# Graph attention on one core: eight of the sixteen regrouping transfers of a pair issued by ScalarE instead of SyncE

## The chip, the core and the metric

The kernel runs on one core of one Trainium2 chip. The metric is the device time of one execution in microseconds. The core has five engines that run side by side and meet only through semaphores: TensorE (PE in the profile), VectorE (DVE), ScalarE (ACT), GpSimd (POOL) and SyncE (SP). In the kernel before, SyncE issues every transfer.

## The reference

The inputs are x (8 batches, 1024 tokens, 256 channels), a row-normalised adjacency matrix for each batch (1024 by 1024), and the weights of one attention layer with 8 heads of 32 channels. All is float32.

```python
q, k, v = (x @ W.T + b, split into 8 heads of 32)
logits = jnp.einsum('bhqd,bhkd->bhqk', q, k) / np.sqrt(DK)
logits = logits + jnp.log(jnp.clip(adj, ADJ_MIN, None))[:, None, :, :]
attn = jax.nn.softmax(logits, axis=-1)
out = jnp.einsum('bhqk,bhkd->bhqd', attn, v)
out = layer_norm(x + (out @ Wo.T + bo), gamma, beta)
```

## The kernel before

The work is cut into 32 pairs. A pair `g` is two tiles of 128 query rows, and four pairs make a batch (`PPB` is 4; `i` is the pair's place in its batch, 0 to 3). A pair has sixteen units, one for each of the 8 heads and 2 tiles, in the order `ORDER`; a unit is a block of 128 queries by 1024 keys. Each engine has its own program that goes through steps `j` = 0 to 15, one per unit, and runs ahead or behind the others as the semaphores allow.

For unit `j`: TensorE makes the scores (line 534), three units ahead of its step. VectorE adds the log of the adjacency and takes the row maximum (`logits`, line 833), also three steps ahead: at step `j` it does unit `j + 3`. ScalarE takes the exponential and the row sum (`exponential`, line 714), two steps ahead: at step `j` it does unit `j + 2`; the row sum is read out by a second small instruction of the same line. Then the probabilities have to be transposed so that the keys lie on the partitions:

- Twelve units are transposed by TensorE in two halves (line 563) into a ring of three PSUM banks, and copied to `probs_T` by ScalarE (line 767; 20 halves in a pair) or VectorE (line 900; 4 halves, `VECTOR_TAKES_A`).
- Four units (heads 4 and 5, steps 0, 3, 6 and 9) are transposed by VectorE in blocks of 32 by 32 (`turn`, line 848) into `turned_probs`. Such a transpose leaves each block in its own group of 32 partitions, so sixteen transfers from SBUF to SBUF, 128 KB each, put them in place in `probs_T` of heads 4 to 7: source group `i` of four by destination group `gr` of four (`regroup`, line 331).

The sixteen transfers of a pair wait for two things: that TensorE has used up the values of the pair before (`pv_done`), and that the fourth `turn`, of step 9, is done (`turned_ready`). All of them count up one semaphore, `regrouped`. It is waited for in two places of the next pair: VectorE at step 0, since `turn(g + 1, 0)` overwrites `turned_probs` (line 847), and TensorE at step 2, where the product of probabilities and values of heads 4 to 7 begins (line 574 and line 592, `PV_PREV`).

SyncE's program is one written order, which is the order in its queue. For a pair it is, around the regrouping: loads for the next pair (`load_q_early`, lines 304 and 306, behind the scores of unit 11), in the last pair of a batch also keys of the next batch (`load_k`, line 296, three of 1 MB each before the regrouping and one behind it), then `regroup(g, 0)` and `regroup(g, 1)` (eight transfers), the load of an adjacency tile (line 319, behind `logits` of unit 13), `regroup(g, 2)` and `regroup(g, 3)` (eight transfers), the store of a projection for the next batch (lines 339 and 374), the load of `x_bo` (line 440), another adjacency tile, `load_q_late` (line 310).

ScalarE's program for a step: at step 12 the log of an adjacency tile (line 708), then `exponential`, at step 12 of pairs 1 and 3 of a batch `split_x` (line 681), then the copies out of the ring. In steps 0, 6 and 9 it also evacuates a projection (line 696).

Of the kernel before, what the change touches and what calls it, by code (L numbers as in the profile page):

```python
# [12 lines left out]
DK = D // H  # L13
# [21 lines left out]
QUADS = 2  # L35
# [9 lines left out]
GROUPS = P // DK  # L45
# [5 lines left out]
TURNED_HEADS = (4, 5)  # L51
TURNED_UNITS = QT * len(TURNED_HEADS)
# [16 lines left out]
RESID_STEPS = (9, 9)  # L69
STATS_STEPS = (10, 11)  # L70
VECTOR_TAKES_A = (4, 5, 11, 12)


def unit(j):

    return ORDER[j]
# [56 lines left out]
def graph_attention(nc, x, xT, adj, wqT, wkT, wvT, woT, bq, bk, bv, bo, gamma, beta, out):  # L133
# [10 lines left out]
    with ExitStack() as ctx:  # L144
# [26 lines left out]
        turned_probs = sb("turned_probs", [P, GROUPS, len(TURNED_HEADS), KT, QT, DK])  # L171
# [25 lines left out]
        probs_T = [sb(f"probs_T{q}", [P, QH, KT, PAIR]) for q in range(QUADS)]  # L197
# [38 lines left out]
        turned_ready = sem("turned_ready")  # L236
        regrouped = sem("regrouped")
        inv_ready = sem("inv_ready")
        inv_widened = sem("inv_widened")
        pv_done = sem("pv_done")  # L240
# [23 lines left out]

        REGROUPS = 16 * GROUPS * GROUPS

        block = ctx.enter_context(nc.Block())


        @block.sync  # L270
        def _(sp):
# [45 lines left out]
            def load_adj(n):  # L317

                sp.dma_start(adj_log[n % ADJ_SLOTS][:], adj_rows[n * P:(n + 1) * P, :]).then_inc(adj_loaded[n % ADJ_SLOTS], 16)

            def regroup(g, i):

                if i == 0:
                    if g > 0:

                        sp.wait_ge(pv_done, QUADS * g)
                    sp.wait_ge(turned_ready, TURNED_UNITS * (g + 1))
                placed = probs_T[1][:, 0:len(TURNED_HEADS)].rearrange("p h k q -> p (h k q)").rearrange(
                    "p (i n) -> p i n", i=GROUPS)
                for gr in range(GROUPS):  # L330
                    sp.dma_start(placed[gr * DK:(gr + 1) * DK, i, :],  # L331
                                 turned_probs[i * DK:(i + 1) * DK, gr].rearrange("p h k t r -> p (h k t r)")
                                 ).then_inc(regrouped, 16)

            def store_parts(o, m, tokens, parts, sem):

# [46 lines left out]
            def attend(g, b, i, has_prev, has_cur, has_next, projecting):  # L383
                if not has_cur:
                    store_out(g - 2)
                    store_out(g - 1)
                    return
                last_of_batch = i == PPB - 1
                if g >= 2:
                    store_out(g - 2)  # L390
                if projecting and i == 0:

                    sp.wait_ge(x_lo_ready, HALVES * (b + 1) + 1)
                    load_x(x_raw, b + 1, 1)
                if i == 2 and b + 2 < B:

                    sp.wait_ge(x_lo_ready, HALVES * (b + 2))
                    load_x(x_raw, b + 2, 0)
                if i == 0 and has_prev:
                    wait_stored(b, (0, 0))  # L400

                    sp.wait_ge(pv_done, QUADS * g - 1)
                    load_v(0, b)
                if projecting:
                    store_projection(g, b, i, 0)
                if last_of_batch and has_next:

                    wait_stored(b, (STORES[-1] + STORES[2], STORES[-1] + STORES[1]))

                    sp.wait_ge(scores_ready, UNITS * g + 8)  # L410
                    load_k(0, b + 1)
                if i == 0 and has_prev:

                    sp.wait_ge(pv_done, QUADS * g)
                    load_v(1, b)
                if last_of_batch and has_next:
                    sp.wait_ge(scores_ready, UNITS * g + 10)
                    load_k(2, b + 1)
                if projecting:
                    store_projection(g, b, i, 1)  # L420
                if has_next:

                    sp.wait_ge(scores_ready, UNITS * g + QUAD_LAST[0] + 1)
                    load_q_early(g + 1)
                    if last_of_batch:
                        load_k(1, b + 1)
                regroup(g, 0)
                regroup(g, 1)
                if 2 * g + 3 < QT * PAIRS:

                    sp.wait_ge(logits_ready, UNITS * g + 14)
                    load_adj(2 * g + 3)
                regroup(g, 2)
                regroup(g, 3)
                if projecting:
                    store_projection(g, b, i, 2)
                if has_prev:

                    sp.wait_ge(resid_ready, QT * g)
                sp.dma_start(x_bo[:], x_rows[bass.ds(g * PAIR, PAIR), :]  # L440
                             .rearrange("(s p) d -> p s d", p=P)).then_inc(x_loaded, 16)
                if 2 * g + 4 < QT * PAIRS:

                    sp.wait_ge(logits_ready, UNITS * g + UNITS)
                    load_adj(2 * g + 4)
                if has_next:

                    sp.wait_ge(scores_ready, UNITS * g + UNITS)
                    load_q_late(g + 1)
                    if last_of_batch:  # L450
                        load_k(3, b + 1)
# [215 lines left out]
        def _(act):  # L667
# [42 lines left out]
            def exponential(g, j):  # L710

                head, t = unit(j)
                act.wait_ge(logits_ready, UNITS * g + j + 1)
                nc.scalar.activation(neg_logits[j % LSLOTS][:], neg_logits[j % LSLOTS][:], ACT.Exp,  # L714
                                     bias=neg_max[j % LSLOTS][:], scale=-1.0,
                                     accum_out=row_sum[head // QH][g % 2][:, t, head % QH:head % QH + 1]
                                     ).then_inc(probs_ready, 1)
# [10 lines left out]
            def attend(g, b, i, has_prev, has_cur, has_next, projecting):  # L728
                for j in range(UNITS):
                    if has_cur and j == LOG_STEP:  # L730
                        log_adjacency(g, 1)
                    if has_next and j == LOG_NEXT_STEP:
                        log_adjacency(g + 1, 0)
                    if has_cur:
                        if j + EXP_AHEAD < UNITS:
                            exponential(g, j + EXP_AHEAD)
                        elif has_next:
                            exponential(g + 1, j + EXP_AHEAD - UNITS)
                        head, t = unit(j)
                        if j == 0 and not has_prev:  # L740

                            act.wait_ge(first_stored, 16 * 16)
                        if j in QUAD_FIRST and has_prev:

                            act.wait_ge(pv_done, QUADS * g + QUAD_FIRST.index(j) - 1)
                    if j == SPLIT_STEP and projecting and i == 1:
                        split_x(x_raw, b + 1, 1)
                    if j == SPLIT_STEP and i == 3 and b + 2 < B:
                        split_x(x_raw, b + 2, 0)
                    for half in range(2):  # L750
                        if half == 1 and j == INV_STEPS[1] and has_prev:
                            copy_inverse(g - 1, 1)
                        if half == 1 and j == INV_STEPS[0] and has_cur:
                            copy_inverse(g, 0)
                        if half == 1 and j in PROJ_STEPS and projecting:
                            n = PROJ_STEPS.index(j)
                            h, o = i // 2, OUTS_PAIR * (i % 2) + n
                            if o < 4:
                                if not (isinstance(b, int) and b == 0 and i == 0 and o < 2):

                                    act.wait_ge(stored[o % 2], 16 * (STORES[-1] * (HALVES * b + h) + STORES[o // 2]))
                                high_part(proj_out[o % 2][:, 0, :], ring[bank_of(g, ("proj", n))][:, :],
                                          OUTS * (HALVES * (b + 1) + h) + o + 1, o)
                        use = ("ab"[half], j)
                        if has_cur and not turned(j) and evacuator(use) == "scalar":
                            act.wait_ge(half_b_ready if half else half_a_ready, straight_units(g, j))
                            nc.scalar.copy(probs_T[head // QH][:, head % QH, half * HK:(half + 1) * HK, t * P:(t + 1) * P],  # L767
                                           ring[bank_of(g, use)][:, :].rearrange("p (k q) -> p k q", k=HK)
                                           ).then_inc(scalar_evac, 1)
# [259 lines left out]
```

## Time and profile before

| | |
|---|---|
| median of 3 runs | 1208.06 us (1206.88 to 1223.78) |
| the profiled execution | 1207.08 us, its span 1205.3 us |
| mean granted TensorE clock | 0.972 |
| busy: PE, ACT, DVE, POOL | 92%, 87%, 81%, 36% |
| transfers | 277.95 MB, mean 231 GB/s |

The span is counted from the first to the last instruction. A busy share is an average over the span; PE's is modelled from the sizes of the matmuls. Rows named SPq, ACTq and so on are instructions that the sequencer of an engine does itself, such as issuing a transfer or waiting for a semaphore; they are not counted as busy.

### The profile page before, as it was taken

What the parts mean: (1) busy time and instruction counts of PE and PEld (TensorE: products, weight loads), DVE (VectorE), ACT (ScalarE), POOL (GpSimd) and SP (SyncE); (2) the same over time, 40 slices, a digit from 0 to 9 for tenths busy, and PEclk for the clock granted to TensorE, in tenths of its full rate; (3) what the DMA queues carried; (4) which work ended last, traced back from release to release, by engine and by line L of the source; (5) the groups of instructions that cost most, each with busy time, mean ns of one, the idle gap of its engine ahead of it and who ended that gap; (6) DMA issues with size and microseconds to landing.
All of it is one profiled execution on the core that took longest, in us unless ns stands there. A gap on an engine that the chain in (4) does not pass through costs nothing.

```text
span 1205.3 us, 24996 instructions
## 1 busy us (share of the span) xinstructions
PE 1111.6 (92%) x9344; PEld 803.2 (67%) x9344; DVE 979.9 (81%) x1716; ACT 1048.4 (87%) x1876; POOL 431.2 (36%) x359
## 2 busy tenths in 40 slices
PE   6499998999989998999989999899998999999996
PEld 5367675677766776677767777577776677666664
DVE  4488897888978887889878998689897888788883
ACT  3399998999979998899989999799997999888994
POOL 2012334442244441344442334443224444134434
PEclk9699999999999999899999999899999999989998
DMA  9876787878876789767889678886787778954443
GB/s 344 317 235 176 220 277 225 277 196 250 259 261 211 206 269 272 236 213 215 281 254 280 194 224 279 241 279 173 237 272 248 226 211 254 269 182 122 136 106 97
DMA packets 157622, 277.95 MB, mean 231 GB/s; under 512 B 15680, under 2 KB 87872, under 8 KB 157504
## 3 DMA queue, kind: packets, MB, share of 16 engines
q1 hardware_dynamic: 157504, 276.36, 75.0%
q8 instruction: 76, 1.25, 0.4%
q14 instruction: 42, 0.34, 0.1%
HBM read 126.36 MB, written 82.84 MB: 174 GB/s over the span
## 4 chain that ended last, share of the span: by engine, by line
PE 28%; DVE 22%; SPq 17%; ACT 14%; DMA 12%; issue 6%; POOL 0%; DVEq 0%; POOLq 0%; ACTq 0%
SPq L331 15%; DVE neg_logits L833 11%; PE attn L592 10%; DMA probs_T<-turned_probs 10%; PE ring L563 8%; ACT neg_logits L714 7%; DVE turned_probs L848 6%; PE score L534 5%; ACT probs_T L767 5%; DVE probs_T L900 3%; PE ring L611 2%; PE ring L473 1%; DMA q_parts<-q_out 1%; PE proj L473 1%; ACT proj_out L696 1%
## 5 line engine op out<-in xcount | busy, mean ns | idle before, releaser
L833 DVE CUSTOM_DVE_ANT_0 neg_logits<-score,adj_log 128x1024 f32<-128x1024 f32 x512 | 615.6, 1210 | 122.4 <-PE score L534 122.4
L714 ACT ACTIVATE neg_logits<-neg_logits,neg_max 128x1024 f32<-128x1024 f32 x512 | 594.0, 1160 | 64.4 <-DVE neg_max L833 63.5
L563 PE MATMUL ring<-ident,neg_logits 128*128 128x128 f32 x3072 | 452.7, 278 | 7.6 <-ACT probs_T L767 3.0
L563 PEld LDWEIGHTS ring<-ident,neg_logits 128*128 128x128 f32 x3072 | 354.1, 141 | 147.7 <-issue 95.3
L767 ACT COPY probs_T<-ring 128x512 f32<-128x512 f32 x640 | 352.7, 587 | 30.6 <-PE ring L563 28.9
L534 PE MATMUL score<-k_stack,q_early 128*128 128x512 f32 x768 | 266.9, 436 | 61.6 <-DVE neg_max L833 44.5
L592 PE MATMUL attn<-probs_T,v_sb 128*32 128x256 f32 x4096 | 269.2, 394 | 0.4 <-ACT probs_T L767 0.4
L951 POOL TENSOR_SCALAR adj_log<-adj_log 128x1024 f32<-128x1024 f32 x64 | 178.5, 2791 | 179.0 <-DMA adj_log<-adj 179.0
L981 POOL COPY inv_wide<-inv_sum 128x256 f32<-128x256 f32 x64 | 25.5, 398 | 567.5 <-DVE inv_sum L855 567.5
L848 DVE STREAM_TRANSPOSE turned_probs<-neg_logits 128x1024 f32<-128x1024 f32 x128 | 158.8, 1240 | 40.8 <-DMA probs_T<-turned_probs 37.5
L592 PEld LDWEIGHTS attn<-probs_T,v_sb 128*32 128x32 f32 x4096 | 116.4, 112 | 94.2 <-issue 42.1
L534 PEld LDWEIGHTS score<-k_stack,q_early 128*128 128x128 f32 x768 | 123.6, 193 | 82.5 <-DVE neg_max L833 56.7
L714 ACT ACTIVATION_READ_ACCUMULATOR neg_logits<-neg_logits,neg_max 128x1 f32 x512 | 101.1, 198 | 0.0
L534 PE MATMUL score<-k_stack,q_late 128*128 128x512 f32 x256 | 89.0, 428 | 0.0
L900 DVE COPY probs_T<-ring 128x512 f32<-128x512 f32 x128 | 87.4, 683 | 0.8 <-PE ring L563 0.8
L968 POOL TENSOR_SCALAR normed<-resid,mean_var,rstd 128x256 f32<-128x256 f32 x64 | 78.0, 1226 | 5.7 <-POOL rstd L962 5.6
L708 ACT ACTIVATE adj_log<-adj_log 128x1024 f32<-128x1024 f32 x64 | 68.3, 1067 | 7.0 <-POOL adj_log L951 6.8
L611 PE MATMUL ring<-wo,attn_T 128*128 128x256 f32 x256 | 68.8, 392 | 3.8 <-DVE attn_T L861 0.6
L611 PEld LDWEIGHTS ring<-wo,attn_T 128*128 128x128 f32 x256 | 45.9, 189 | 22.7 <-ACT probs_T L767 15.6
L473 PE MATMUL ring<-x_hi,w_hi 128*128 128x512 f32 x112 | 47.1, 421 | 2.3 <-DVE x_lo L786 2.3
L473 PE MATMUL ring<-x_lo,w_hi 128*128 128x512 f32 x112 | 44.6, 398 | 0.0
L473 PE MATMUL ring<-x_hi,w_lo 128*128 128x512 f32 x112 | 44.1, 394 | 0.0
(59 smaller groups left out, 830.7 us busy)
## 6 DMA issues: line engine op xcount, KB each, us to landing
probs_T<-turned_probs SPq DMA_DIRECT2D x512, 128.0 KB, 4.1
adj_log<-adj SPq DMA_DIRECT2D x64, 512.0 KB, 6.2
k_stack<-k_parts SPq DMA_DIRECT2D x32, 1024.0 KB, 8.6
k_parts<-proj_out SPq DMA_DIRECT2D x56, 512.0 KB, 5.4
q_parts<-proj_out SPq DMA_DIRECT2D x56, 512.0 KB, 4.9
q_early<-q_parts SPq DMA_DIRECT2D x32, 512.0 KB, 4.9
x_raw<-xT SPq DMA_DIRECT2D x16, 512.0 KB, 4.8
q_early<-q_parts SPq DMA_DIRECT2D x32, 256.0 KB, 3.2
```

The lines of the kernel that those rows point to most:

```text
L331: sp.dma_start(placed[gr * DK:(gr + 1) * DK, i, :], turned_probs[i * DK:(i + 1) * DK, gr].rearrange("p h k t r -> p (h k t r)")).then_inc( ...
L473: mm = nc.tensor.matmul(bank, wp[w][:, c, m * P:(m + 1) * P], xp[:, c, :], start=(s == 0), stop=(s == len(terms) - 1))
L534: mm = nc.tensor.matmul(score[j % 2][:, n * TOK:(n + 1) * TOK], queries[:, t * P:(t + 1) * P], k_stack[:, head, n * TOK:(n + 1) * TOK], st ...
L563: mm = nc.tensor.transpose(bank[:, k * P:(k + 1) * P], neg_logits[j % LSLOTS][:, kt * P:(kt + 1) * P], ident[:])
L592: mm = nc.tensor.matmul(attn[hh * DK:(hh + 1) * DK, 0:PAIR], v_sb[:, quad, kt, hh * DK:(hh + 1) * DK], probs, start=(kt == 0), stop=(kt == ...
L611: mm = nc.tensor.matmul(ring[bank_of(g + 1, ("out", t))][:, 0:D], attn_T[quad][:, t * P:(t + 1) * P], wo[:, quad, :], start=(quad == 0), s ...
L714: nc.scalar.activation(neg_logits[j % LSLOTS][:], neg_logits[j % LSLOTS][:], ACT.Exp, bias=neg_max[j % LSLOTS][:], scale=-1.0, accum_out=r ...
L767: nc.scalar.copy(probs_T[head // QH][:, head % QH, half * HK:(half + 1) * HK, t * P:(t + 1) * P], ring[bank_of(g, use)][:, :].rearrange("p ...
L833: nc.vector.tensor_tensor_reduce(neg_logits[j % LSLOTS][:], score[j % 2][:], adj_log[(QT * g + t) % ADJ_SLOTS][:], -1.0, NEVER, ALU.add, A ...
L848: nc.vector.transpose(turned_probs[:, :, TURNED_HEADS.index(head), :, t, :].rearrange("p g k r -> p k g r"), neg_logits[j % LSLOTS][:].rea ...
L900: nc.vector.tensor_copy(probs_T[head // QH][:, head % QH, half * HK:(half + 1) * HK, t * P:(t + 1) * P], ring[bank_of(g, use)][:, :].rearr ...
L951: nc.gpsimd.tensor_scalar(tile[:], tile[:], ADJ_MIN, None, ALU.max).then_inc(adj_clipped, 1)
```

## The change

The first cut of the diff below is common code, the second is in the program of SyncE and the third in that of ScalarE. ScalarE issues the transfers of source groups 2 and 3, two in each of the steps 10 to 13, right behind the `exponential` of the step. Ahead of the first two it waits for the same two semaphores. SyncE keeps the transfers of groups 0 and 1, its waits and all else in the same order.

```diff
+SCALAR_REGROUPS = {10: (2, (0, 1)), 11: (2, (2, 3)), 12: (3, (0, 1)), 13: (3, (2, 3))}
...
+        def regroup(engine, i, groups):
+            for gr in groups:
+                engine.dma_start(placed[gr * DK:(gr + 1) * DK, i, :],
+                                 turned_probs[i * DK:(i + 1) * DK, gr].rearrange("p h k t r -> p (h k t r)")
+                                 ).then_inc(regrouped, 16)
...
-                regroup(g, 0)
-                regroup(g, 1)
+                if has_prev:
+                    sp.wait_ge(pv_done, QUADS * g)
+                sp.wait_ge(turned_ready, TURNED_UNITS * (g + 1))
+                regroup(sp, 0, range(GROUPS))
+                regroup(sp, 1, range(GROUPS))
                 if 2 * g + 3 < QT * PAIRS:
                     sp.wait_ge(logits_ready, UNITS * g + 14)
                     load_adj(2 * g + 3)
-                regroup(g, 2)
-                regroup(g, 3)
...
+                        if j in SCALAR_REGROUPS:
+                            if j == min(SCALAR_REGROUPS):
+                                if has_prev:
+                                    act.wait_ge(pv_done, QUADS * g)
+                                act.wait_ge(turned_ready, TURNED_UNITS * (g + 1))
+                            regroup(act, *SCALAR_REGROUPS[j])
```

## Rows read from the trace of the kernel before

**Rows 1.** The page, busy time, share of the span and instructions of each engine.

```profile
PE 1111.6 (92%) x9344; PEld 803.2 (67%) x9344; DVE 979.9 (81%) x1716; ACT 1048.4 (87%) x1876; POOL 431.2 (36%) x359
```

**Rows 2.** The page, the chain that ended last, shares of the span by line.

```profile
SPq L331 15%; DVE neg_logits L833 11%; PE attn L592 10%; DMA probs_T<-turned_probs 10%; PE ring L563 8%; ACT neg_logits L714 7%; DVE turned_probs L848 6%; PE score L534 5%; ACT probs_T L767 5%; DVE probs_T L900 3%; PE ring L611 2%; PE ring L473 1%; DMA q_parts<-q_out 1%; PE proj L473 1%; ACT proj_out L696 1%
```

**Rows 3.** Waits of the engines over the span: us in total, times, longest us.

```profile
DVE turned_probs L848 <- DMA probs_T<-turned_probs: 37.5, 19, 5.8
```

**Rows 4.** The chain around the end of pair 15: start us, us, what.

```profile
604.30 1.17 DVE turned_probs L848
...
605.54 0.52 SPq L331
...
615.85 7.99 DMA probs_T<-turned_probs
```

**Rows 5.** Timeline of SP there: start us, us, engine, line, operation, count.

```profile
603.77 0.62 SPq L296 DMA_DIRECT2D k_stack<-k_parts  x1
605.54 5.29 SPq L331 DMA_DIRECT2D probs_T<-turned_probs  x8
610.87 0.58 SPq L319 DMA_DIRECT2D adj_log<-adj  x1
611.50 4.95 SPq L331 DMA_DIRECT2D probs_T<-turned_probs  x8
```

**Rows 6.** Timeline of DVE there; in brackets the idle time before, and its releaser.

```profile
620.55 0.38 DVE L861 TENSOR_TENSOR attn_T<-attn,inv_bcast 128x256 f32<-128x256 f32 x1
623.97 1.25 DVE L848 STREAM_TRANSPOSE turned_probs<-neg_logits 128x1024 f32<-128x1024 f32 x1 [3.05 <-DMA probs_T<-turned_probs]
```

**Rows 7.** Pairs 7, 8, 14, 15, 16, from turn to turn: us, busy by engine, PEclk, DMA, GB/s.

```profile
297.90:336.00 38.10, 36.25 (x313) 27.04 (x311) 31.10 (x56) 35.11 (x64) 12.99 (x12) 1.00 0.90 273
336.00:373.20 37.20, 34.57 (x281) 24.64 (x282) 29.93 (x53) 31.87 (x58) 13.48 (x12) 0.95 0.84 258
552.30:586.80 34.50, 34.10 (x287) 24.42 (x286) 29.95 (x55) 32.57 (x60) 13.73 (x12) 1.00 0.75 230
586.80:624.00 37.20, 36.28 (x313) 27.04 (x311) 31.12 (x56) 35.38 (x64) 11.96 (x11) 1.00 0.93 282
624.00:660.60 36.60, 33.97 (x275) 23.55 (x276) 29.96 (x54) 30.51 (x57) 13.43 (x12) 0.95 0.83 256
```

**Rows 8.** The same view, the 3 us after the wait of rows 6.

```profile
627.50:630.50 3.00, 3.00 (x35) 1.55 (x37) 2.94 (x5) 2.69 (x7) 2.92 (x4) 0.62 0.08 29
```

**Rows 9.** The same view, 3 us each while pair 15 regroups, and just behind.

```profile
608.50:611.50 3.00, 3.00 (x28) 2.40 (x30) 3.00 (x5) 3.00 (x6) 0.00 (x0) 1.00 1.02 277
614.50:617.50 3.00, 3.00 (x42) 1.93 (x38) 3.00 (x6) 3.00 (x6) 0.00 (x0) 1.00 1.04 224
623.80:627.00 3.20, 0.61 (x2) 0.30 (x2) 3.03 (x5) 1.23 (x2) 2.94 (x3) 1.00 0.99 394
```

**Rows 10.** Line 331: all its issues (duration ns); then landing at 610.24, pair 15, and 581.9, pair 14.

```profile
L331 SPq DMA_DIRECT2D probs_T<-turned_probs x512: 507/592/2218, 69.8 to 1185.6; - x171
...
DMA to landing us min/median/max: 6.8/6.8/6.8
...
DMA to landing us min/median/max: 3.9/3.9/3.9
```

**Rows 11.** Timeline of ACT, steps 10 to 13 of pair 15.

```profile
606.62 1.15 ACT L714 ACTIVATE neg_logits<-neg_logits,neg_max 128x1024 f32<-128x1024 f32 x1
...
614.64 1.15 ACT L714 ACTIVATE neg_logits<-neg_logits,neg_max 128x1024 f32<-128x1024 f32 x1
615.69 0.19 ACT L714 ACTIVATION_READ_ACCUMULATOR neg_logits<-neg_logits,neg_max 128x1 f32 x1
615.79 1.06 ACT L767 COPY probs_T<-ring 128x512 f32<-128x512 f32 x2
```

**Rows 12.** A wait that ACT's sequencer did itself (line 680), and the timeline of ACT around it.

```profile
L680 ACTq EVENT_SEMAPHORE  x1: 38/38/38, 543.1 to 543.1; - x1
...
542.58 1.05 ACT L708 ACTIVATE adj_log<-adj_log 128x1024 f32<-128x1024 f32 x1
543.53 1.14 ACT L714 ACTIVATE neg_logits<-neg_logits,neg_max 128x1024 f32<-128x1024 f32 x1
544.57 0.19 ACT L714 ACTIVATION_READ_ACCUMULATOR neg_logits<-neg_logits,neg_max 128x1 f32 x1
```

More of the change, by code:

```diff
@@ L265, in graph_attention @@
         REGROUPS = 16 * GROUPS * GROUPS
+        placed = probs_T[1][:, 0:len(TURNED_HEADS)].rearrange("p h k q -> p (h k q)").rearrange("p (i n) -> p i n", i=GROUPS)
+        def regroup(engine, i, groups):
[3 more added lines that the diff above has]
+                                 ).then_inc(regrouped, 16)
         block = ctx.enter_context(nc.Block())
@@ L319, in load_adj @@
                 sp.dma_start(adj_log[n % ADJ_SLOTS][:], adj_rows[n * P:(n + 1) * P, :]).then_inc(adj_loaded[n % ADJ_SLOTS], 16)
[L321 to L333, printed above, removed]
             def store_parts(o, m, tokens, parts, sem):
```

## The prediction

> **What bounds the kernel now.** I read the page first. PE is busy 92% and ACT 87% of the span [rows 1], so no engine is idle enough to say at once what binds. The chain by line is more telling: the largest single entry is SP issuing the regrouping transfers, 15%, and another 10% is the last of them landing [rows 2]. That share is no price by itself: the chain counts an issue even where an engine has as much work in the same time. What the regrouping costs is the time in which somebody stands still for it, and that is one row of the waits: VectorE ahead of the next pair's first turn, 37.5 us in 19 waits [rows 3].
>
> Next I followed one such wait. In pair 15 the fourth turn ends at 605.5, SP issues eight transfers, an adjacency load and eight more up to 616.45, and the last issued, at 615.85, lands 7.99 us later [rows 4, 5]. VectorE has nothing to do from 620.93 (the end of attn_T) and turns at 623.97 [rows 6].
>
> Cutting the span from turn to turn shows two kinds of pair. An ordinary one (pair 14 here) takes 34.5 us with ACT busy 32.57 and PE 34.10: it has no wait for the regrouping, and ACT and PE are full. The last pair of a batch and the pair behind it take 38.1 + 37.2 and 37.2 + 36.6 [rows 7]. There are seven such boundaries with keys of a next batch. The second of the two pays for the first one's wait too: after the gap PE's granted clock is 0.62 over 3 us, a mix of its two levels of 1.2 and 2.4 GHz, where it was 1.00 before [rows 8].
>
> **SP's side.** Eight issues leave its queue, at 0.63 us each from start to start (5.29 us for eight, less the one long one, and 4.95 + 0.04 for the other eight [rows 5]): 5.0 us a pair. Nothing waits for SP's issues as such in an ordinary pair. The adjacency load keeps its wait for unit 13 and so its place; the projection store, x_bo, and the loads behind move forward by up to 5 us. They are needed no earlier than now, and they now compete with ScalarE's transfers.
>
> **ACT's side.** The 8 issues cost ACT's sequencer 8 x 0.63 = 5.0 us a pair, 161 us in 32 pairs, in 128 chunks of two, 1.26 us each. What counts is how much of a chunk delays the copy behind it. The trace of before has no transfer issued by ACT, so I bound it. From the start of an exponential to the start of the copy behind it pass 1.15 us (614.64 to 615.79) [rows 11]: with the sequencer at the issue just when the exponential starts, 0.11 us of the chunk is left over. But the sequencer is earlier. The wait of line 680 stands behind log, exponential and read-out in program order; ACT's sequencer did it at 543.1, when the exponential (543.53) and the read-out (544.57) had not begun [rows 12]. So it runs at least 0.4 us ahead, and a chunk ends some 0.3 us before the copy can start. Lower bound: 0. Upper bound: the sequencer gets to the issue only when the read-out is over, and all of it is exposed, 161 us; rows 12 speak against that. In between, issues are not all alike: the median is 592 ns, the longest 2218 [rows 10]. I take 4 us in total, 0.03 us a chunk, nearer the lower bound because rows 12 are the nearest thing to this edit. The two waits cost nothing: the fourth turn is over at 605.5 and the exponential of step 10 starts at 606.62 [rows 4, 11], and the values of the previous pair were done by its step 7. If ACT does wait there, the copies of step 10, their PSUM banks and then TensorE are behind it.
>
> **When the data is there.** ScalarE's last chunk goes with the exponential at 614.64, so it ends at about 615.9, or 615.5 with the lead, against 616.45 now. The issue itself is hardly earlier; the landing is what changes. SP's eighth transfer, issued at 610.24, landed 6.8 us later, at 617.0 [rows 10]: a backlog of keys and queries lay ahead of it. In the worst case six of ScalarE's eight transfers, 0.79 MB, come in between; at 224 GB/s [rows 9] that is 3.5 us, so 620.5. ScalarE's own transfers do not stand behind that backlog if its queue is served beside SP's; with the 3.9 us of a pair without backlog [rows 10] the last lands at 619.8, with the 7.99 us of now at 623.9. I take the first. VectorE can turn at 620.93, so both are just in time and the wait goes. In ordinary pairs the last transfer lands at about 585.9 and the turn starts at 586.8: 0.9 us of margin, which an earlier issue keeps.
>
> On this the Trainium skill speaks against the change. "DMA: Bandwidth & Descriptors", section "Issuing engines are not separate DMA queues", says that transfers run on the same 16 engines whoever issues them, and that issuing from several engines saves only the sequencer's time to issue. It is taken up in the second case below; by it alone the sum would be 1193.
>
> **What the wait gives back.** Not its full length, since ACT is full: over a boundary ACT is busy 35.11 + 31.87 = 66.98 and 35.38 + 30.51 = 65.89, mean 66.4. With the idle time of an ordinary pair, 34.50 - 32.57 = 1.93, twice, two such pairs need 70.3 us; they take 75.3 and 73.8, mean 74.55 [rows 7]. That is 4.3 us a boundary, 30 us in seven. The other end is every wait of rows 3 given back in full, 37.5 us, and above that what the clock loses behind the gaps.
>
> **Sum.** 1207.1 (the profiled execution, 1.0 below the median of the runs) - 30 + 4 = 1181. Against the median that is 1182; I give 1181.
>
> **Rivals.**
> 1. *The transfers are bound by the DMA engines, not by their issue.* For it: the engines' share is 1.02 to 1.04 throughout, and they move only 224 GB/s there, where the loads behind reach 394 [rows 9]. Then what leaves the way of the last regrouping transfer is only the adjacency load, 512 KB at 224 GB/s, 2.3 us, and part of the store and of x_bo comes in its place. Half the gain is left: 1207 - 15 + 1 = 1193. This is the skill's rule of above, as a mechanism of this kernel. Against it: the backlog in front stands in SP's queue alone.
> 2. *The chunk shows a little.* If ACT's issues take 0.8 instead of 0.63, a chunk is 1.64 us from start to start, and with 0.4 us of lead 0.1 us is exposed, without it 0.5: 13 to 62 us, say 30, and the gain is gone: 1207.
> 3. *Two issuers in each other's way (slower).* The chunks of steps 10 and 11 fall in the time in which SP issues its eight, 605.5 to 610.8 [rows 5, 11]. If an issue then takes twice as long, the chunk is 2.5 us, of which 1.15 + 0.4 is covered: 0.95 us exposed, twice a pair, 61 us in 32 pairs, in an engine that has 1.9 us of idle time a pair. 1207 - 30 + 61 = 1238. It decides from an exposed 0.23 us a chunk over all 128, where 30 us are eaten up. SP's own long issues (2218 ns, rows 10) show that an issue can be held up; no row shows two issuers at once. "Perfetto Trace Analysis", section "DMA Instruction — HWDGE (DVE, Sync)", says that the block that generates descriptors is shared and locked by one sequencer at a time, which is this case.
> 4. *ACT's sequencer issues only when its engine is through.* 161 - 30 = 131 us more: 1338. Rows 12 speak against it.
>
> **How the numbers follow.** The forecast has 0.44, with 1170 to 1192 as its own range; the first rival 0.18, the second 0.14, the third 0.14 (1215 to 1260), the fourth 0.06, and 0.04 for more than the forecast, where the clock stays up and all waits are given back, below 1168. About 2% (24 us) is what a measurement of this kernel can tell from no change: faster is below 1184, slower above 1232. Faster: 0.32 of the forecast's 0.44, and the 0.04: 0.36. Slower: 0.10 of the third, 0.06, 0.04 of the second with its upper bound: 0.20. The rest, 0.44, is within 2%. The range is 1168 to 1240: it leaves out the fourth case, the upper part of the third and the lowest 0.04, together under 0.2.
>
> **What the profile of after would show.** The wait of rows 3 nearly gone, and pairs 7, 8, 15 and 16 of rows 7 near 35 us each; the clock of rows 8 at 1.00. ACTq issues at about 0.6 us, starting before or with their exponential; the copy behind an exponential still 1.15 us after its start, so ACT's idle time of 1.93 us in an ordinary pair unchanged. If SP's last regroup lands past 621 in pair 15, the first rival holds; if the copy starts later than 1.15 us, or ordinary pairs are longer than 34.5, the second or third, by whether only steps 10 and 11 show it. A last landing on ScalarE's queue of 6 us or more would make the prediction wrong even with all chunks hidden.

## The result and the profile after

The changed kernel takes 1253.66 us (median of 4 runs, 1249.3 to 1258.87) against 1208.49 us before: a ratio of 1.035, with a 95% interval of 1.028 to 1.042. It is slower by about 45 us, where 1181 us had been forecast, and outside the range of 1168 to 1240. A second set of runs, on a later occasion, gave 1.032 (1.027 to 1.037). One execution each of two later runs was in a slow state (1535 us of f3_act4_k1 and 1365 us of g4_after_again), and is left out of their ratios and times.

First the page of the kernel after: busy time, the hardware queues (packets, MB, share of 16 engines) and the chain by line.

```profile
PE 1122.8 (90%) x9344; PEld 805.9 (64%) x9344; DVE 982.0 (78%) x1716; ACT 1051.8 (84%) x1876; POOL 429.8 (34%) x359
...
q1 hardware_dynamic: 145216, 242.79, 62.2%
q10 hardware_dynamic: 12288, 33.57, 10.3%
...
DMA probs_T<-turned_probs 12%; DMA adj_log<-adj 9%; DVE neg_logits L839 8%; PE attn L591 7%; ACT neg_logits L713 7%; PE ring L562 6%; ACT probs_T L773 6%; PE score L533 5%; DVE turned_probs L854 5%; SPq L274 4%; ACTq L274 3%; PE ring L610 2%; POOL adj_log L957 2%; DVE probs_T L906 2%; POOL normed L974 2%
```

The change did what it says. A second queue, q10, carries 33.57 MB, which is 256 transfers of 128 KB. SP's issues fell from 15% of the chain [rows 2] to 4%, and ACT's are 3%. What grew is the landing, from 10% to 12%, and a new entry of 9%, the landing of an adjacency tile. No engine has much more work: ACT is busy 1051.8 us where it was 1048.4, PE 1122.8 where it was 1111.6 [rows 1].

Then the waits (us in total, times, longest us):

```profile
DVE turned_probs L854 <- DMA probs_T<-turned_probs: 58.1, 28, 3.6
...
ACT adj_log L707 <- POOL adj_log L957: 34.3, 12, 5.0
...
ACT probs_T L773 <- issue: 14.8, 21, 2.0
```

VectorE's wait for the regrouping rose from 37.5 us in 19 waits [rows 3] to 58.1 us in 28: it used to stand mostly at the ends of batches (28.9 of the 37.5 us, in the seven turns behind a last pair) and now stands nearly everywhere. At those seven turns it became shorter, 20.3 us in all; the other turns went from 8.6 to 37.8 us. Two waits are new in size: ScalarE for an adjacency tile that POOL clipped late, 34.3 us where the kernel before had 6.8, and ScalarE's copies behind its own issues, 14.8 us where there were none. The three rises come to 62.9 us, more than the 46 us by which the span grew, so they can't simply be added up. The third may be counted too low: the copy at 599.23 below is put down to TensorE, whose transposes of that half were over at 598.0, while the sequencer was at its issue until 599.19.

Measured from turn to turn as in rows 7, but as the mean over all pairs except the first and the last two, the loss lies in the inner pairs of a batch (us):

| pair of its batch | before | after |
|---|---|---|
| first (7 pairs) | 36.7 | 38.4 |
| second (8) | 34.2 | 36.3 |
| third (7) | 34.5 | 38.1 |
| last (7) | 38.3 | 36.9 |

Over all batches the second and third pairs lose 42 us. A last pair gains 1.4 us, a part of the gain that the change was made for, and the pair behind it loses 1.7, where ScalarE waits for the tile (28 of the 34.3 us stand there).

Pair 14, an ordinary pair of 34.50 us before [rows 7], takes 36.90 us now. Its SP timeline after (start us, us, engine, line, operation, count), then ACT's issues there with one exponential and the copies behind the last chunk, the landing of the last issue, and VectorE's next turn:

```profile
587.56 5.74 SPq L274 DMA_DIRECT2D probs_T<-turned_probs  x8
593.34 0.59 SPq L330 DMA_DIRECT2D adj_log<-adj  x1
593.97 1.08 SPq L336 DMA_DIRECT2D q_parts<-proj_out  x2
595.09 1.03 SPq L439 DMA_DIRECT2D x_bo<-x  x1
596.42 1.30 SPq L330 DMA_DIRECT2D adj_log<-adj  x1
597.76 1.64 SPq L321 DMA_DIRECT2D q_late<-q_parts  x1
```

```profile
592.23 0.52 ACTq L274 DMA_DIRECT2D probs_T<-turned_probs  x1
592.23 1.17 ACT L713 ACTIVATE neg_logits<-neg_logits,neg_max 128x1024 f32<-128x1024 f32 x1
592.77 0.74 ACTq L274 DMA_DIRECT2D probs_T<-turned_probs  x1
...
596.43 1.01 ACTq L274 DMA_DIRECT2D probs_T<-turned_probs  x1
596.59 1.16 ACT L713 ACTIVATE neg_logits<-neg_logits,neg_max 128x1024 f32<-128x1024 f32 x1
597.48 1.71 ACTq L274 DMA_DIRECT2D probs_T<-turned_probs  x1
597.64 0.20 ACT L713 ACTIVATION_READ_ACCUMULATOR neg_logits<-neg_logits,neg_max 128x1 f32 x1
599.23 1.07 ACT L773 COPY probs_T<-ring 128x512 f32<-128x512 f32 x2 [1.39 <-PE ring L562]
...
597.48 8.24 DMA probs_T<-turned_probs
...
605.84 1.25 DVE L854 STREAM_TRANSPOSE turned_probs<-neg_logits 128x1024 f32<-128x1024 f32 x1 [2.57 <-DMA probs_T<-turned_probs]
```

The last regrouping transfer was issued at 597.48, 10.0 us after the end of the fourth turn, which is no later than before (581.9 in rows 10, 10.9 us after it). But it landed after 8.2 us instead of 3.9 [rows 10]. Between 593.34 and 599.4 SP issued six transfers: the adjacency tile that always was there, and five more (1.0 MB of projection, 256 KB of x_bo, 512 KB of adjacency, 256 KB of q_late). In the kernel before, those five stood behind the last regrouping transfer, in the same queue. Pair 14 is one of the better third pairs: in the mean of the seven third pairs the last issue starts 11.2 us behind the fourth turn, where it was 10.5 before, as ScalarE's issues beside SyncE's later ones are themselves longer (in pair 10 the last four take 2.50 us for two, then 2.09 and 1.03). In the other pairs it starts at 9.0 to 9.2 us instead of 10.7 to 11.7.

The DMA engines meanwhile were not slow. Three stretches of the kernel after from 9 us behind the end of the fourth turn on, then the same of pair 14 before (columns as in rows 7):

```profile
596.50:599.50 3.00, 3.00 (x40) 1.87 (x35) 2.17 (x4) 1.61 (x4) 0.00 (x0) 1.00 1.00 341
599.50:602.50 3.00, 2.54 (x28) 1.63 (x21) 1.09 (x3) 3.00 (x7) 1.25 (x1) 1.00 1.06 378
602.50:605.80 3.30, 3.30 (x21) 2.83 (x20) 0.77 (x4) 3.30 (x8) 3.04 (x4) 1.00 0.94 279
...
580.00:583.00 3.00, 3.00 (x38) 1.92 (x42) 2.17 (x5) 3.00 (x6) 1.29 (x1) 1.00 1.06 277
583.00:586.00 3.00, 3.00 (x37) 2.30 (x26) 1.09 (x3) 2.45 (x6) 2.73 (x4) 1.00 1.00 287
586.00:589.00 3.00, 3.00 (x19) 2.51 (x17) 3.00 (x6) 3.00 (x7) 2.92 (x3) 1.00 1.02 360
```

They moved 341, 378 and 279 GB/s, where pair 14 before had 277, 287 and 360. That is 3.1 MB in 9.3 us, of which the five transfers that used to stand behind are up to 2 MB. VectorE was waiting for none of those.

### The profile page after: what moved, and what is told of

Its sections match the earlier page's. It is cut to its first block, busy times and chain, and to the rows that moved or that the text cites. A ratio compares the mean times of both kernels' runs of the same rounds, so it can differ in the third digit from the quotient of the medians.

```text
span 1251.4 us, 25027 instructions
## 1 busy us (share of the span) xinstructions
PE 1122.8 (90%) x9344; PEld 805.9 (64%) x9344; DVE 982.0 (78%) x1716; ACT 1051.8 (84%) x1876; POOL 429.8 (34%) x359
## 3 DMA queue, kind: packets, MB, share of 16 engines
q10 hardware_dynamic: 12288, 33.57, 10.3%
## 4 chain that ended last, share of the span: by engine, by line
PE 25%; DMA 23%; DVE 16%; ACT 14%; POOL 8%; issue 6%; SPq 4%; ACTq 3%; DVEq 0%; POOLq 0%
DMA probs_T<-turned_probs 12%; DMA adj_log<-adj 9%; DVE neg_logits L839 8%; PE attn L591 7%; ACT neg_logits L713 7%; PE ring L562 6%; ACT probs_T L773 6%; PE score L533 5%; DVE turned_probs L854 5%; SPq L274 4%; ACTq L274 3%; PE ring L610 2%; POOL adj_log L957 2%; DVE probs_T L906 2%; POOL normed L974 2%
## 5 line engine op out<-in xcount | busy, mean ns | idle before, releaser
L591 PE MATMUL attn<-probs_T,v_sb 128*32 128x256 f32 x4096 | 273.9, 399 | 0.7 <-ACT probs_T L773 0.7
L854 DVE STREAM_TRANSPOSE turned_probs<-neg_logits 128x1024 f32<-128x1024 f32 x128 | 158.9, 1241 | 66.3 <-DMA probs_T<-turned_probs 58.1
L707 ACT ACTIVATE adj_log<-adj_log 128x1024 f32<-128x1024 f32 x64 | 68.4, 1068 | 34.3 <-POOL adj_log L957 34.3
L610 PEld LDWEIGHTS ring<-wo,attn_T 128*128 128x128 f32 x256 | 45.9, 189 | 20.3 <-ACT probs_T L773 13.2
```

The costliest lines, as they stand in the source:

```text
L591: mm = nc.tensor.matmul(attn[hh * DK:(hh + 1) * DK, 0:PAIR], v_sb[:, quad, kt, hh * DK:(hh + 1) * DK], probs, start=(kt == 0), stop=(kt == ...
L610: mm = nc.tensor.matmul(ring[bank_of(g + 1, ("out", t))][:, 0:D], attn_T[quad][:, t * P:(t + 1) * P], wo[:, quad, :], start=(quad == 0), s ...
L854: nc.vector.transpose(turned_probs[:, :, TURNED_HEADS.index(head), :, t, :].rearrange("p g k r -> p k g r"), neg_logits[j % LSLOTS][:].rea ...
```

## The experiments

The theories were: **A**, SyncE's later transfers, moved forward, share the DMA engines with ScalarE's regrouping transfers, which then land late; **B**, the issues on ScalarE (or two issuers at once) cost the time; **C**, two queues slow regrouping transfers whatever runs beside them. Ratios are to the kernel before on the same chip.

**e1_hold_landed**, the changed kernel with one wait more:

```diff
                     load_adj(2 * g + 3)
+                sp.wait_ge(regrouped, REGROUPS * (g + 1))
                 if projecting:
                     store_projection(g, b, i, 2)
```

> The changed kernel, with one wait more in SyncE's program: behind the adjacency load of unit 13 it waits until all sixteen regrouping transfers of the pair have landed, and only then issues the projection store, x_bo, the second adjacency load and q_late. Theory A (SyncE's later transfers, moved forward by 5 us, share the DMA engines with ScalarE's regrouping transfers, which then land late): VectorE's wait for the regrouping falls from 58 to under 20 us and the time to 1190 to 1215. Theory B (the issues on ScalarE cost time): stays above 1240. Theory C (regrouping transfers out of two queues slow each other down, whatever runs beside them): the wait stays at 40 us or more, time above 1235.

Measured: 0.997 (0.9935 to 1.0005). All of the loss is gone with ScalarE still issuing its eight. The waits:

```profile
DVE turned_probs L855 <- DMA probs_T<-turned_probs: 22.6, 13, 2.6
...
ACT adj_log L708 <- POOL adj_log L958: 29.3, 14, 4.0
...
ACT probs_T L774 <- issue: 7.7, 15, 1.4
```

VectorE's wait went to 22.6 us, a little more than expected and less than the kernel before has. The second and third pairs of a batch are back at 34.6 and 34.7 us, and the last issue of a third pair starts 9.5 us behind its fourth turn. ScalarE's transfers land after 5.4 us in the median, where it was 6.8 in the changed kernel. Theories B and C fall as the main cause. The wait for the adjacency tile stayed at 29.3 us: the tile is issued ahead of the new wait and beside ScalarE's transfers in either case. It is a fitting reason why a shorter wait on VectorE than before gives no shorter time than before: the last pair of a batch takes 36.9 us, 1.4 less than before, and the first of the next 37.3, 0.6 more.

**e2_hold_issue** has `sp.wait_ge(logits_ready, UNITS * g + UNITS)` in the same place instead.

> The changed kernel, with SyncE held behind the adjacency load only until the logits of unit 15 are there, which is about when ScalarE issues its last two regrouping transfers. The later transfers start some 3 us later than in the changed kernel, but still beside the last regrouping transfers. Theory A: between the two, 1205 to 1240. Theory B and theory C: 1240 or more, as the changed kernel.

Measured: 1.002 (0.9987 to 1.0054), VectorE's wait 36.9 us. As theory A has it, it lies between the two, though its interval overlaps a little with that of e1_hold_landed. Most of the harm is done by transfers that start before ScalarE's last chunk.

**e3_tiny**, the kernel before and issues without traffic:

```diff
+                        if 10 <= j <= 13 and has_cur:
...
+                            for n in range(2):
+                                nc.scalar.dma_start(tiny_dst[:, 2 * (j - 10) + n, :], tiny_src[:]).then_inc(tiny_moved, 16)
```

> The kernel before (SyncE issues all sixteen), and ScalarE issues eight small transfers of 32 x 64 bytes a pair, between two scratch tiles, in the places and behind the waits of the change. It has the issues of the change on ScalarE without their traffic. Theory A and theory C: 1203 to 1214, the kernel before. Theory B: the 128 chunks cost what the change lost, 1240 or more.

Measured: 0.9985 (0.9951 to 1.0019). As many issues without their traffic cost nothing that can be measured, so B in that form is refuted by itself too. It says nothing of issues that take longer beside traffic of their own queue; e1_hold_landed, which has that traffic, shows them as 7.7 us of held-up copies. The waits, and the row of the small transfers among the DMA issues (KB each, us to landing):

```profile
ACT probs_T L783 <- issue: 5.4, 13, 1.1
...
tiny_dst<-tiny_src ACTq DMA_DIRECT2D x256, 2.0 KB, 4.5
```

ScalarE did stand still for its issues for 5.4 us in all, and the kernel had room for that.

**e4_order**, all on SyncE, a change of order alone:

```diff
-                regroup(g, 2)
-                regroup(g, 3)
                 if projecting:
                     store_projection(g, b, i, 2)
...
+                regroup(g, 2)
+                regroup(g, 3)
```

(The load of x_bo also comes ahead of the two.)

> The kernel before, all on SyncE, with the projection store and the load of x_bo issued ahead of the second eight regrouping transfers instead of behind them: the same later transfers go first, with one queue and nothing on ScalarE. Theory A: 0.5 to 1.25 MB more lie ahead of the last regrouping transfer, which lands 2 to 4 us later in every pair but the last four; with 1 us of margin in an ordinary pair the time is 1240 to 1310. Theory B and theory C: near 1208, as nothing is issued by ScalarE and there is one queue.

Measured: 1.092 (1.0834 to 1.1006), 1324 us, somewhat above the 1240 to 1310 expected. VectorE's wait:

```profile
DVE turned_probs L848 <- DMA probs_T<-turned_probs: 115.0, 29, 7.7
```

One queue, nothing on ScalarE, and a change of order alone costs more than twice what the change cost. What it costs is seen in its pair 14, where the first of the sixteen is issued at 628.88 and the eighth is out at 634.49 (SP's timeline behind the adjacency tile, then the landing of the last):

```profile
635.16 0.97 SPq L339 DMA_DIRECT2D q_parts<-proj_out  x2
636.17 1.38 SPq L438 DMA_DIRECT2D x_bo<-x  x1
637.59 6.22 SPq L331 DMA_DIRECT2D probs_T<-turned_probs  x8
...
643.18 4.51 DMA probs_T<-turned_probs
```

SP waits for no semaphore between its two groups of eight. The last regrouping transfer is issued 14.3 us behind the first and lands 4.5 us later; in the kernel before it was 10.8 us (571.13 to 581.9) and 3.9 [rows 10]. So of the 4.1 us by which it lands later, 3.5 are a later issue, behind the issues of what goes first and with longer ones of its own. The run shows that the order in SyncE's queue matters. It does not show transfers sharing the DMA engines; that is shown by e1_hold_landed.

**f4_hold_adj** is e1_hold_landed with its wait behind the store and x_bo, ahead of the second adjacency tile.

> The changed kernel, with SyncE held until the regrouping has landed, not ahead of the projection store but behind it and behind x_bo, ahead of the second adjacency load and q_late. It tells which of the later transfers does the harm. Theory A in its simple form (each byte that goes beside counts alike): store and x_bo are about half of the 1.3 to 2.1 MB, so the time is about half way, 1215 to 1240. If it is the adjacency load and q_late: near 1208. If it is store and x_bo: near 1250.

Measured: 1.008 (1.0054 to 1.011), VectorE's wait 30.5 us. Some three tenths of the way from e1_hold_landed to the changed kernel: the store and x_bo do some of the harm, the adjacency tile and q_late, though issued last, more of it. ScalarE's waits for its own issues, 14.2 us, are as long as in the changed kernel, so what they have above the 7.7 us of e1_hold_landed comes with the store and x_bo.

**f1_act4**, four on ScalarE and twelve on SyncE:

```diff
-SCALAR_REGROUPS = {10: (2, (0, 1)), 11: (2, (2, 3)), 12: (3, (0, 1)), 13: (3, (2, 3))}
+SCALAR_REGROUPS = {10: (3, (0, 1)), 11: (3, (2, 3))}
...
                     load_adj(2 * g + 3)
+                regroup(sp, 2, range(GROUPS))
```

> The changed kernel with four of the sixteen transfers on ScalarE instead of eight (source group 3, steps 10 and 11); SyncE issues group 2 behind the adjacency load as before, so its later transfers stand behind twelve regrouping transfers, the last issued at about T + 8 us (T is the end of the fourth turn) instead of T + 11. Theory A (later transfers overtake what is still to come from ScalarE's queue): ScalarE's four are issued by T + 5.5, before any later transfer, so nothing overtakes them; VectorE's wait falls under 30 us and the time is 1185 to 1208. Theory C (two queues in themselves slow the regrouping): above 1215.

Measured: 1.0037 (0.9978 to 1.0096), no gain; the median of 1213.9 is outside what theory A gave. As expected, the pairs inside a batch have hardly a wait. But the pairs at the ends of batches kept theirs, 3.5 to 4.7 us each, with a total of 34.9 us over all. In those seven pairs the last issue ended 10.4 us behind the fourth turn in the mean, later than the 8 expected, since SyncE's first eight took 7.2 us there, but earlier than the 12.3 of before. The next turn came no sooner (19.8 us behind the fourth, 19.6 before). So taking issues off SyncE does not help where the kernel before has its wait, even with no later transfer issued ahead of a regrouping one. What makes that wait had to be something else, and the next run shows what.

**f2_k1_behind**, the kernel before with one load moved in SyncE's order:

```diff
-                    if last_of_batch:
-                        load_k(1, b + 1)
...
                 regroup(g, 2)
                 regroup(g, 3)
+                if last_of_batch and has_next:
+                    load_k(1, b + 1)
```

> The kernel before, all on SyncE, with one 1 MB load of keys (heads 2 and 3 of the next batch, pairs 3 of a batch only) issued behind the sixteen regrouping transfers instead of ahead of them. If what lies ahead of the regrouping in the one queue is what makes the wait of the kernel before, the seven waits of 3 to 6 us shrink to under 1.5 us, while the keys, issued at T + 11, may now be late for the scores of unit 4 by 1 to 3 us: 1190 to 1208. If the issue time on SyncE made the wait: no change, 1208.

Measured: 0.967 (0.9629 to 0.9715), 1174 us. It beats both kernels, and by more than expected. The waits, and pairs 7 and 8 (columns as in rows 7):

```profile
DVE turned_probs L848 <- DMA probs_T<-turned_probs: 10.1, 9, 2.3
PE score L534 <- DMA k_stack<-k_parts: 8.7, 8, 1.7
...
295.50:329.60 34.10, 33.84 (x299) 25.15 (x299) 31.06 (x56) 32.40 (x59) 14.13 (x12) 1.00 0.87 264
329.60:365.60 36.00, 35.16 (x293) 25.36 (x292) 29.99 (x54) 33.91 (x62) 11.64 (x11) 1.00 0.94 301
```

Pair 7 went from 38.10 to 34.10 us, pair 8 from 37.20 to 36.00 [rows 7]. The keys come a little late now (8.7 us of waits in all). Over all pairs, the last of a batch went from 38.3 to 34.1 us. SP still issues all sixteen, in 11.5 us in its pair 15 (594.52 to 606.04) against 10.9. The wait of the kernel before was 1 MB of keys ahead of the regrouping in the queue, not the issuing.

**f3_act4_k1** is both of these edits together.

> Both: four of sixteen on ScalarE, and the 1 MB of keys behind the regrouping. Theory A: the keys go 3 us earlier than in the run before, so they are less late: 1178 to 1200. Theory C: 1210 or more.

Measured: 0.976 (0.971 to 0.9805), 1185 us. That is within the expectation, but slower than f2_k1_behind alone: ScalarE's four cost about 0.9%. The two intervals overlap a little, so I take the sign of the difference and not its size.

**g4_after_again**, the changed kernel a second time.

> The changed kernel once more, beside the next three on one chip, for the size of the change: all theories 1245 to 1260.

Measured: 1.032 (1.0266 to 1.0368).

**g1_change_k1**, the changed kernel with the keys behind the regrouping.

> The changed kernel with the 1 MB of keys issued behind the regrouping in SyncE's order, as in f2_k1_behind. Theory A says two separate things: what lies ahead of the regrouping makes the wait at pairs 3 of a batch, and what runs beside it makes the wait at all others. Here the keys leave the first place and join the second (they are issued at T + 7, beside ScalarE's last four), so little is won: 1225 to 1250. If the issue order did not matter on two queues: 1253 as the changed kernel; if the keys ahead were the larger part of the harm: below 1215.

Measured: 1.011 (1.0043 to 1.0172), 1221 us, a little better than expected: two thirds of what the change lost came back. VectorE's wait is still 50.8 us in 30 waits, and ScalarE's wait for the adjacency tile fell from 34.3 to 6.3 us. So the late tile needs both, keys ahead of it and ScalarE's transfers beside it: e1_hold_landed and the changed kernel have both and wait 29.3 and 34.3 us, the kernel before has the keys alone and waits 6.8 us, this one has ScalarE's transfers alone and waits 6.3 us. What runs beside the regrouping still makes the turn late. With the keys moved in both, the change costs more than without: 1.011 here against 0.967 for f2_k1_behind.

**g2_hold_k1**, with SyncE held as in e1_hold_landed, and the keys first behind the wait.

> The same with SyncE held until the regrouping has landed, and then the keys first. Nothing overtakes ScalarE's transfers. The keys go at T + 14 instead of T + 11, so they land 2 to 3 us later than in f2_k1_behind and the scores of unit 4 wait longer. If issuing on ScalarE brings nothing by itself: 1176 to 1195, no better than f2_k1_behind with 1174. If the shorter run of issues on SyncE is worth something once overtaking is excluded: below 1170.

Measured: 0.993 (0.990 to 0.9955), 1203 us, slower than expected.

```profile
PE score L534 <- DMA k_stack<-k_parts: 25.6, 8, 5.0
...
DVE turned_probs L855 <- DMA probs_T<-turned_probs: 7.2, 11, 1.5
```

The regrouping is as good as in f2_k1_behind (7.2 against 10.1 us), but the keys are now late by up to 5.0 us. Holding a queue until data has landed protects that data and leaves the DMA engines idle meanwhile: in e1_hold_landed SP issued nothing from 578.2 to 587.6 in its pair 14, and from 583 to 587 the DMA engines' share was 0.48. Placing the transfer behind the others in one queue does the same without the gap.

**g3_k1_v1**, f2_k1_behind with the values of heads 4 to 7 behind the regrouping as well:

```diff
-                if i == 0 and has_prev:
-
-                    sp.wait_ge(pv_done, QUADS * g)
-                    load_v(1, b)
...
                 regroup(g, 2)
                 regroup(g, 3)
+                if i == 0 and has_prev:
+                    load_v(1, b)
```

> f2_k1_behind (all on SyncE) with the 0.5 MB load of the values of heads 4 to 7, in the first pair of each batch, behind the regrouping as well; they are needed only at step 2 of the next pair. If 0.5 MB less ahead of the regrouping shortens the seven waits of 1 to 2.3 us that f2_k1_behind keeps in first pairs: 1164 to 1174. If not: 1174, or slower where the values come late.

Measured: 0.965 (0.9605 to 0.9692), median 1167.9 us, the lowest of all runs. It was not run beside f2_k1_behind, and their intervals overlap, so the further step is likely and not shown. It also takes away SyncE's wait for TensorE at that place (`pv_done`, 57.5 us in 7 times in f2_k1_behind), so it is not a matter of the 0.5 MB alone. VectorE's wait is nearly gone:

```profile
DVE turned_probs L846 <- DMA probs_T<-turned_probs: 3.1, 4, 1.2
```

## Why the prediction was wrong, point by point

**What bounds the kernel.** That the regrouping costs what somebody waits for, 37.5 us, and that an ordinary pair is full, held. The size of the prize held too: 4.3 us a boundary, 30 us in seven, and f2_k1_behind, which takes that wait away, saved 4.8 us a boundary (4.2 in the last pair, 0.6 in the one behind) and 3.3% in all, some 39 us. The clock loss behind the gaps is a fitting reason for the surplus; it was not tried by itself.

**SP's side: the step that failed.** "They are needed no earlier than now, and they now compete with ScalarE's transfers" stood there with no price, and that was the price. Five later transfers of up to 2 MB left their place behind the last regrouping transfer and went beside ScalarE's. The sum had no term for this; the second and third pairs of a batch lost 42 us by it. e1_hold_landed gives the whole loss back when those transfers are held. The text asked whether the moved transfers come too late, and not what they now pass.

**When the data is there.** ScalarE's last was to land at 619.8, "with the 3.9 us of a pair without backlog". It took 8.2 us in the pair shown, and 6.8 us in the median over ScalarE's 256. The other end, 7.99 us, was written down and was nearer. The prediction had named the sign itself, a last landing of 6 us or more on ScalarE's queue, and it came. The 3.9 us came from a transfer behind which all of SP's later ones stood in the same queue; out of ScalarE's queue, those five ran beside it. The prediction then said that in ordinary pairs there are "0.9 us of margin, which an earlier issue keeps". In pair 14 the last issue was only some 1 us earlier, in most third pairs it was later, and the landing in pair 14 was 4 us longer. That turned the second and third pairs of a batch, which had hardly a wait, into pairs that mostly end in one of 1 to 3 us.

**A wait that was not in the sum.** The adjacency tile behind SP's eight transfers is issued at the same place as before, but ScalarE's transfers run beside it. In the last pairs of a batch, where the keys are ahead of it as well, it takes 12.2 us to land in the median of seven, against 9.6 before. POOL clips it late and ScalarE waits 34.3 us. It was listed as keeping "its place", which is true of the issue and not of the landing.

**ACT's side.** The mechanism was right. The sequencer issues while its engine works on the exponential, in 0.61 us in the median. The lead of 0.4 us was not there in the two chunks above: one starts with its exponential at 592.23, the other 0.16 us ahead of it. The fourth rival (131 us) did not happen, and e3_tiny puts the pure cost at nothing measurable. The size was off in the changed kernel: 14.8 us of copies held up against the 4 taken. The chunk that held up a copy above had issues of 1.01 and 1.71 us; the longest of all was 2.19 us, as SP's own were up to 2.22 [rows 10]. What makes an issue long was not measured: e3_tiny, without ScalarE's traffic, still has some of up to 1.69 us.

**The rivals.** The first had the right mechanism, transfers bound by the DMA engines and not by their issue, and the wrong sign: it counted "part of the store and of x_bo" as taking the place of the adjacency tile, and did not add the adjacency tile and q_late behind them. It gave 1193 where adding them would have given a loss. The third, the slower one, gave 1238 for the wrong reason: two issuers at once were not visibly slower, as SP's issues took 0.597 us in the median beside ScalarE's and 0.592 before. No case had an ordinary pair lose its margin to a late landing.

On the rule of the Trainium skill weighed there ("DMA: Bandwidth & Descriptors", section "Issuing engines are not separate DMA queues"), the traces agree in its first half, that transfers of both issuers share the engines: a regrouping transfer out of ScalarE's queue took 6.8 us to land, and 5.4 us once SyncE's later transfers were held back (e1_hold_landed). In its second half, that only issue time is saved, f1_act4 shows that even this was worth nothing here.

**What stays open.** How the DMA engines share themselves between the two queues was not measured by itself, only its result. Some of the slower landing remains with SyncE held (5.4 us against 4.1 for all sixteen on SyncE), so a smaller part by theory C is not excluded. Why four transfers on ScalarE cost about 0.9% in f3_act4_k1 was not separated.

## What to carry to other kernels

Before transfers move to a second queue, list what stood behind them in the first: a queue's order is also what keeps transfers that nobody waits for from passing those that somebody does. Where a transfer lands late, look first at the bytes ahead of it and beside it, and only then at who issues it; a long run of issues in the chain of waits says when the transfers start, not that issuing binds. The cheap repair is to move what is not urgent behind what is, as long as its own consumer stays in time: 1 MB of keys moved by a few lines gave 3.3% here, where eight transfers on another engine lost 3.5%.

## What the runs showed of the hardware

- ScalarE's sequencer issues a transfer in 0.61 us (median, 0.514 to 2.191) beside a running exponential, and 256 such issues with no traffic to speak of left the time at 0.9985 of the kernel before.
- A transfer of 2 KB out of ScalarE's queue took 4.5 us to land in the median of 256 (1.9 to 9.2), more than the 4.1 us of a 128 KB transfer in the kernel before: in this traffic a transfer's size said little of its landing.
- With ScalarE's transfers beside them, SyncE's later ones land later too, though they were issued earlier: x_bo took 10.6 us in the median where it took 5.8 before, q_late 9.8 where it took 6.0.
